# Linear attention: the input's normalisation on ScalarE, and the head mask product with a PSUM column as a broadcast tensor

## The chip, the cores and the metric

One core of one Trainium2 chip runs the kernel. The metric is the device time of one execution in microseconds. Engines are named as in the profile: PE (TensorE), DVE (VectorE), ACT (ScalarE), POOL (GpSimd), SP (SyncE); PEld is PE's loading of weights.

## The reference

The model has two layers, each with an attention and a feed-forward part, and each part is modulated by rows made from a condition. Only the first part of the first layer matters here, a linear attention on x of 8 batches x 512 tokens x 128:

```python
mod = (_silu(L0_c) @ L0_wmod).reshape(8, 6, 1, -1)
sa, ca, ga, sb, cb, gb = (mod[:, i] for i in range(6))
h = _layernorm(x) * (1 + ca) + sa
# _L0_attn_ref(h):
xn = _layer_norm(h, gamma, beta)
q, k, v = split(xn @ Wqkv)                      # 16 heads of 8
q = elu(q) + 1.0;  k = elu(k) + 1.0
kv = einsum('bhld,bhle->bhde', k, v)
out = einsum('bhld,bhde->bhle', q, kv) / (einsum('bhld,bhd->bhl', q, k.sum(axis=2)) + 1e-6)
x = x + ga * (h + out @ Wout)
h = _layernorm(x) * (1 + cb) + sb               # input of the next part
```

There are three layer norms per batch: of x (number 0), of h (number 1) and of the new x (number 2).

## The kernel before

All of x stays in SBUF as `X`, with 4 tiles of 128 tokens x 128 channels per batch (`TPB` = 4); `h` lies beside it. Every engine runs its own program, written by hand, over the batches: `by_batch` calls `step(b)` for b = -3 to 1 one after the other, then a hardware loop for b = 2, 3 and 4, then 5 to 9 one after the other. Semaphores order the engines; `exists(b)` leaves out batches that are not there. The engines work on different batches in one step: in step b the attention of batch b ends, batch b+1 is projected, batch b+2 is normalised a second time, and of batch b+3 the first statistics are taken. A step is as long as the slowest ring of waits among the engines.

The first normalisation of a batch: DVE takes the statistics of x (`measure_x`, lines 73 to 79), POOL the power -1/2 (`power`, L215). One step later DVE subtracts the mean and multiplies by the power, four tiles (`layer_norm_apply`, L85), then multiplies by the row 1 + ca (L447); POOL adds the row sa (`shift_h`, L220). This is `scale_h`.

The other two normalisations are done on ACT: DVE makes a shift of minus mean times power (`negative_shift`, L436), and ACT computes power * x + shift with scale and bias per partition (`normalise`, L281, four instructions): number 2 gives `h2`, number 1 gives `hn`. ACT's order in a step is hnT(b+1) (L298), the exponentials and copies of batch b+1 (L270 to L275), copies of batch b-2 (L286, L288), oT(b) (L304), a row of scores (L293), then h2(b-1) and hn(b+2).

PE's order in a step: keys times values of batch b (L355), transposes of hn(b+1) (L338), numerators of batch b (L362), which read `kv`, projections of batch b+1 (L344 and L346), transposes of h2(b-2) (L338), of o(b) (L383), the scores (L387), the output product (L392).

DVE's order in a step:

```python
keys_values(b)                # L461, L462: kv = kv_ps * head_mask; kv_ready
scale_h(b + 2)                # L85, L447: h_scaled
measure(2, b - 1)             # waits for x_ready from POOL's L234
outputs(b); measure_x(b + 3); measure(1, b + 2)
negative_shift(2, b - 1); features(b + 1)
# attn = attn_ps + h (L506); negative_shift(1, b + 2); modulation(b + 3) if b < -1
```

In `keys_values` the last 16 columns of `kv` are the mask times the column of key sums, which is read from PSUM as a scalar per partition (L462). POOL's order in a step: the two rows of h2(b-2) (L225, L227), `shift_h(b + 2)`, three powers, then the gate and the sum of batch b (L232, L234). A barrier of all engines ends the stage.

Of the kernel before, what the change touches and what calls it, by code (L numbers as in the profile page):

```python
# [8 lines left out]
ALU = mybir.AluOpType  # L9
ACT = mybir.ActivationFunctionType  # L10
AX = mybir.AxisListType
ds = bass.ds

P = 128
B, L, D = 8, 512, 128
TPB = L // P
# [65 lines left out]
def layer_norm_apply(dve, src, dst, mv, rstd):  # L82

    for c in range(TPB):
        ins = dve.tensor_scalar(dst(c), src(c), mv[:, c, 0:1], rstd[:, c:c + 1], ALU.subtract, ALU.mult)  # L85
    return ins
# [7 lines left out]
def attention0_phase(nc, ctx, m, dram):  # L94
# [4 lines left out]
    with ExitStack() as scope:  # L99
        def sb(name, shape, dt=F32):  # L100
# [26 lines left out]
        h2, h2T = sb("h2", [P, TPB, D]), sb("h2T", [P, L])  # L127
        s_row = sb("s_row", [ROUTES, L])
        names = ("c_loaded modh_in mod_in mod1_in x0_in x_in w_in c_exp_ready silu_ready silu0_ready modh_ps mod_ps mod_copied mod_ready mod0_stored mod1_stored bc_first_in bc_in setup_step ones_ready "
                 "measure0_step measure1_step measure2_step var0_ready var1_ready var2_ready rstd0_ready rstd1_ready rstd2_ready shift1_ready shift2_ready h_step h_scaled h_ready "  # L130
                 "hn_ready hnT_ps hnT_ready q_ps kvin_ps q_act k_act v_ready feat_ready kv_ps kv_ready num_ps den_step o_ready oT_ps oT_ready attn_ps attn_read attn_gated x_ready "
                 "h2_raw h2_scaled h2_ready h2_kept h2T_ps h2T_ready s_ps s_ready s_stored").split()
        S = {n: nc.alloc_semaphore("a_" + n) for n in names}
# [31 lines left out]
        def exists(b):  # L165
            return not isinstance(b, int) or 0 <= b < B
# [10 lines left out]
        with nc.Block() as block:  # L177
# [75 lines left out]
            @block.scalar  # L253
            def _(act):
                nc.scalar.preload_act_table_set("natural_log_exp_and_others")
                for name, dst in W_LOADS:
                    act.dma_start(dst, dram[name]).then_inc(S["w_in"], 16)
                act.wait_ge(S["c_loaded"], 16)
                nc.scalar.activation(c_exp[:, :], c_in[:, :], ACT.Exp, scale=-1.0).then_inc(S["c_exp_ready"], 1)
                for layer in range(2):  # L260
                    act.wait_ge(S["mod_ps"], layer + 1)
                    nc.scalar.copy(mod[:, layer, 0:4, :], ps[0:B, 2 * layer, :].rearrange("b (s d) -> b s d", d=D))
                    nc.scalar.copy(mod[:, layer, 4:6, :], ps[0:B, 2 * layer + 1, 0:2 * D].rearrange("b (s d) -> b s d", d=D)).then_inc(S["mod_copied"], 1)
                act.wait_ge(S["w_in"], 16 * len(W_LOADS))

                def features(b):

                    act.wait_ge(S["q_ps"], b + 1)
                    since(act, S["feat_ready"], b)
                    nc.scalar.activation(q_exp[:, :], ps[:, 1, :], ACT.Exp)  # L270
                    nc.scalar.activation(q_pos[:, :], ps[:, 1, :], ACT.Relu).then_inc(S["q_act"], 1)
                    act.wait_ge(S["kvin_ps"], b + 1)
                    nc.scalar.activation(k_exp[:, :, :], kvin[:, :, 0:D], ACT.Exp)
                    nc.scalar.activation(k_pos[:, :, :], kvin[:, :, 0:D], ACT.Relu).then_inc(S["k_act"], 1)
                    nc.scalar.copy(v1[:, :, 0:D], kvin[:, :, D:2 * D]).then_inc(S["v_ready"], 1)  # L275

                def normalise(k, b, src, dst, ready):

                    act.wait_ge(S[f"shift{k}_ready"], b + 1)
                    for c in range(TPB):  # L280
                        ins = nc.scalar.activation(dst[:, c, :], src(c), ACT.Identity, scale=rstd[k][:, c:c + 1], bias=shift[k][:, c:c + 1])  # L281
                    ins.then_inc(S[ready], 1)

                def keep(b):
                    act.wait_ge(S["h2_ready"], b + 1)
                    nc.scalar.copy(tiles(H, b), h2[:, :, :]).then_inc(S["h2_kept"], 1)  # L286
                    act.wait_ge(S["h2T_ps"], b + 1)
                    nc.scalar.copy(h2T[:, :], ps[:, 0, :]).then_inc(S["h2T_ready"], 1)  # L288

                def router_scores(b):  # L290
                    act.wait_ge(S["s_ps"], b + 1)
                    since(act, S["s_stored"], b * 16)
                    nc.scalar.copy(s_row[:, :], s_ps).then_inc(S["s_ready"], 1)  # L293

                def step(b):
                    if exists(b + 1):
                        act.wait_ge(S["hnT_ps"], b + 2)
                        nc.scalar.activation(hnT[:, :], ps[:, 0, :], ACT.Identity, bias=beta[:, 0:1], scale=gamma[:, 0:1]).then_inc(S["hnT_ready"], 1)  # L298
                        features(b + 1)
                    if exists(b - 2):  # L300
                        keep(b - 2)
                    if exists(b):
                        act.wait_ge(S["oT_ps"], b + 1)
                        nc.scalar.copy(oT[:, :], ps[:, 4, :]).then_inc(S["oT_ready"], 1)  # L304
                    if exists(b - 2) and not ending(b - 2):
                        router_scores(b - 2)
                    if exists(b - 1):
                        if exists(b - 2):
                            act.wait_ge(S["h2_kept"], b - 1)
                        normalise(2, b - 1, lambda c: X[:, ds((b - 1) * TPB + c, 1), :].rearrange("p c d -> p (c d)"), h2, "h2_raw")  # L310
                    if exists(b - 2) and ending(b - 2):
                        router_scores(b - 2)
                    if exists(b + 2):

                        since(act, S["hnT_ps"], b + 2)
                        normalise(1, b + 2, lambda c: h[:, ds((b + 2) * TPB + c, 1), :].rearrange("p c d -> p (c d)"), hn, "hn_ready")

                by_batch(act, step)

# [78 lines left out]
            def _(dve):  # L398
# [38 lines left out]

                def scale_h(b):

                    link = Chain(dve, S["h_step"], b)  # L440
                    dve.wait_ge(S["rstd0_ready"], b + 1)
                    link(layer_norm_apply(dve, lambda c: X[:, b * TPB + c, :], lambda c: h[:, b * TPB + c, :], mv[0], rstd[0]))
                    if isinstance(b, int) and b == 1:
                        dve.wait_ge(S["bc_first_in"], 32)
                    if isinstance(b, int) and b == 2:
                        dve.wait_ge(S["bc_in"], 16)
                    dve.tensor_tensor(tiles(h, b), tiles(h, b), bc(b, CA), ALU.mult).then_inc(S["h_scaled"], 1)  # L447
                    link.ends_at(1)

                def features(b):  # L450
                    since(dve, S["num_ps"], b)
# [5 lines left out]
                def keys_values(b):  # L457
                    if isinstance(b, int) and b == 0:
                        dve.wait_ge(S["w_in"], 16 * len(W_LOADS))
                    dve.wait_ge(S["kv_ps"], b + 1)  # L460
                    dve.tensor_tensor(kv[:, 0:D], kv_ps[:, 0:D], head_mask[:, 0:D], ALU.mult)  # L461
                    dve.tensor_scalar(kv[:, D:], head_mask[:, D:], kv_ps[:, D:D + 1], None, ALU.mult).then_inc(S["kv_ready"], 1)  # L462

                def outputs(b):
                    link = Chain(dve, S["den_step"], b * 2)
# [17 lines left out]
                def step(b):  # L483
                    if exists(b - 2) and ending(b - 2):
                        finish(b - 2)
                    if exists(b):
                        keys_values(b)
                    if exists(b + 2):
                        scale_h(b + 2)
                    if exists(b - 1):  # L490
                        dve.wait_ge(S["x_ready"], b)
                        measure(2, b - 1, lambda c: X[:, (b - 1) * TPB + c, :])
                    if exists(b):
                        outputs(b)
                    if exists(b + 3):
                        measure_x(b + 3)
                    if exists(b + 2):
                        dve.wait_ge(S["h_ready"], b + 3)
                        measure(1, b + 2, lambda c: h[:, (b + 2) * TPB + c, :])
                    if exists(b - 1):  # L500
                        negative_shift(2, b - 1)
                    if exists(b + 1):
                        features(b + 1)
                    if exists(b):
                        dve.wait_ge(S["attn_ps"], b + 1)
                        dve.tensor_tensor(attn[:, :, :], attn_ps, tiles(h, b), ALU.add).then_inc(S["attn_read"], 1)  # L506
                    if exists(b + 2):
                        negative_shift(1, b + 2)
                    if isinstance(b, int) and b < -1:
                        modulation(b + 3)  # L510
# [2189 lines left out]
```

## Time and profile before

| | us |
|---|---|
| median of 3 runs | 1590.36 (1583.77 to 1590.97) |
| the profiled execution, its own time | 1581.66 |
| its span, first to last instruction | 1579.9 |
| busy: PE, DVE, ACT, POOL | 1322.3, 1187.7, 1043.1, 887.2 |
| the linear attention | from 0 to about 149 of the span |

The numbers in the rows further down are microseconds from the start of the span. A row of the timeline gives start, duration, engine, line, operation and tiles, the count of instructions that it merges, and in brackets the idle time of that engine just before and what ended it.

### The profile page before, as it was taken

The numbers are of one execution on the slowest core, as the hardware profiler recorded it, in microseconds if no ns is written. First come the engines' busy times: TensorE is split into PE (matmuls) and PEld (weight loads), VectorE is DVE, ScalarE is ACT, GpSimd is POOL, SyncE is SP. The second block draws the span as 40 slices with busy tenths as digits, with TensorE's granted clock in tenths as the row PEclk, the third lists the DMA queues.
The fourth block names the chain that finished last, engine by engine and source line by source line (L and its number), as shares of the span: only waits on it lengthen the run. The fifth ranks groups of instructions, "written<-read, shape, count | busy, mean of one in ns | idle before, by whom it ended". The sixth has DMA issues, their size and how long they took to land. (4 is left out here: it accounts for less than half of the span.)

```text
span 1579.9 us, 30646 instructions
## 1 busy us (share of the span) xinstructions
PE 1322.3 (84%) x9681; PEld 947.6 (60%) x9681; DVE 1187.7 (75%) x3641; ACT 1043.1 (66%) x2268; POOL 887.2 (56%) x591
## 2 busy tenths in 40 slices
PE   4674899989996799896998888866888888888887
PEld 2552466656665477674444445454777777777776
DVE  5984677757765888953356666756999999999996
ACT  3563677767775244432667676615988888888885
POOL 2663243334333133332334343417999999999997
PEclk7996999989998779986899999976999999999999
DMA  8001000000000100001323222200000000000000
GB/s 262 1 1 68 1 1 2 2 3 2 1 2 28 34 21 28 0 1 62 108 87 100 82 67 67 68 1 1 5 5 6 3 5 5 3 5 3 5 5 9
DMA packets 32741, 45.77 MB, mean 29 GB/s; under 512 B 4916, under 2 KB 23988, under 8 KB 32248
## 3 DMA queue, kind: packets, MB, share of 16 engines
q1 hardware_dynamic: 31480, 43.98, 8.6%
q8 instruction: 59, 0.97, 0.3%
q10 hardware_dynamic: 1152, 0.41, 0.1%
q14 instruction: 50, 0.41, 0.1%
HBM read 42.04 MB, written 2.34 MB: 28 GB/s over the span
## 5 line engine op out<-in xcount | busy, mean ns | idle before, releaser
L2311 POOL TENSOR_TENSOR e_pair<-e_ex 128x1024 f32<-128x1024 f32 x256 | 480.7, 1920 | 14.5 <-ACT e_ex L2346 14.5
L2520 DVE SCALAR_TENSOR_TENSOR e_share<-e_pair,e_best,e_ps 128x1024 f32<-128x1024 f32 x256 | 320.8, 1273 | 4.3 <-ACT e_ps L2354 3.5
L2354 ACT ACTIVATE e_ps<-e_pair,e_norm 128x1024 f32<-128x1024 f32 x256 | 281.8, 1116 | 53.9 <-DVE e_share L2520 33.5
L2429 PE MATMUL e_ps<-ident,e_share 128*128 128x128 f32 x2048 | 253.3, 275 | 16.0 <-DVE e_share L2520 14.1
L2429 PEld LDWEIGHTS e_ps<-ident,e_share 128*128 128x128 f32 x2048 | 229.1, 141 | 40.4 <-DVE e_share L2520 22.9
L662 POOL TENSOR_TENSOR b_prob<-b_prob,b_rec 128x1024 f32<-128x1024 f32 x64 | 121.3, 1895 | 211.9 <-DVE b_rec L901 211.9
L680 ACT ACTIVATE b_prob<-b_ps,b_nmax 128x256 f32<-128x256 f32 x256 | 117.6, 472 | 3.0 <-DVE b_nmax L895 2.9
L1706 POOL TENSOR_TENSOR d_decay<-d_grow,d_hide 128x512 f32<-128x512 f32 x64 | 82.9, 1308 | 46.3 <-DMA d_grow<-router_scores 46.2
L895 DVE TENSOR_REDUCE b_nmax<-b_ps 128x4 f32<-128x1024 f32 x64 | 77.9, 1217 | 34.5 <-PE b_ps L819 26.2
L1750 ACT ACTIVATE d_decay<-d_decay,d_nsum 128x128 f32<-128x128 f32 x256 | 80.3, 390 | 4.9 <-POOL d_decay L1706 4.9
L1095 POOL TENSOR_TENSOR c_prob<-c_prob,c_rec 128x1024 f32<-128x1024 f32 x16 | 30.3, 1894 | 90.0 <-DVE c_rec L1452 90.0
L774 PE MATMUL b_ps<-b_xnT,w_qkv_l_rows 128*128 128x512 f32 x128 | 69.3, 632 | 10.9 <-ACT b_xnT L702 3.4
L847 PEld LDWEIGHTS b_ps<-b_probT,b_V 128*64 128x64 f32 x1024 | 55.7, 138 | 37.2 <-ACT b_probT L687 22.8
L1784 ACT COPY d_zT<-d_ps 128x512 f32<-128x512 f32 x64 | 37.4, 586 | 55.5 <-PE d_ps L1874 55.5
L829 PE MATMUL b_ps<-ident,b_prob 128*128 128x128 f32 x512 | 71.5, 284 | 2.8 <-DVE b_probT L907 2.0
L847 PE MATMUL b_ps<-b_probT,b_V 128*64 128x128 f32 x1024 | 71.2, 282 | 2.8 <-ACT b_oT L692 2.8
L1903 PE MATMUL d_ps<-d_zT,d_hT 128*128 128x512 f32 x128 | 72.7, 653 | 0.0
L1874 PE MATMUL d_ps<-d_hT,d_qk 128*128 128x512 f32 x128 | 67.9, 646 | 2.4 <-ACT d_zT L1784 1.4
L829 PEld LDWEIGHTS b_ps<-ident,b_prob 128*128 128x128 f32 x512 | 56.4, 143 | 15.2 <-issue 8.5
L2439 PE MATMUL e_ps<-up_rows,e_wT 128*128 128x128 f32 x512 | 62.5, 275 | 1.3 <-DVE e_wT L2526 1.3
L2439 PEld LDWEIGHTS e_ps<-up_rows,e_wT 128*128 128x128 f32 x512 | 59.7, 192 | 1.6 <-DVE e_wT L2526 1.6
L1698 POOL TENSOR_TENSOR d_rstd<-d_var,mhalf 128x4 f32<-128x4 f32 x16 | 16.3, 1018 | 75.2 <-DVE d_var L79 75.2
(350 smaller groups left out, 3082.5 us busy)
## 6 DMA issues: line engine op xcount, KB each, us to landing
d_grow<-router_scores SPq DMA_DIRECT2D x32, 512.0 KB, 3.9
c_score<-token_scores SPq DMA_DIRECT2D x8, 512.0 KB, 3.7
d_eT<-router_scores SPq DMA_DIRECT2D x64, 64.0 KB, 3.0
BC<-mod_rows SPq DMA_DIRECT2D x1, 2560.0 KB, 8.9
BC<-mod_rows SPq DMA_DIRECT2D x1, 2304.0 KB, 10.0
X<-in_x SPq DMA_DIRECT2D x8, 256.0 KB, 7.1
out<-e_y SPq DMA_DIRECT2D x32, 64.0 KB, 1.5
e_wq_rows<-in_e_wq SPq DMA_DIRECT2D x1, 1024.0 KB, 7.7
```

The costliest lines, as they stand in the source:

```text
L662: nc.gpsimd.tensor_tensor(prob[:, g % 2, :, :], prob[:, g % 2, :, :], rec[:, g % 2, :].unsqueeze(2).to_broadcast([P, HPG, KSPAN]), ALU.mul ...
L680: ins = nc.scalar.activation(prob[:, g % 2, hh, :], sim_bank(g)[:, hh, :], ACT.Exp, bias=nmax[:, g % 2, hh:hh + 1], accum_out=total[:, g % ...
L829: ins = nc.tensor.transpose(probT_ps[:, hh * 2 + blk, :], prob[:, g % 2, hh, blk * P:(blk + 1) * P], ident[:, :])
L847: ins = nc.tensor.matmul(av_ps[odd * DH:(odd + 1) * DH, head // 2, :], V[:, par, c + blk, head * DH:(head + 1) * DH], probT[:, g % 2, hh * ...
L895: dve.tensor_reduce(nmax[:, g % 2, :], sim_bank(g), AX.X, ALU.max, negate=True).then_inc(S["max_ready"], 1)
L1706: nc.gpsimd.tensor_tensor(decay[:, k % 4, :, :], grow[:, c % 2, group(hf), :], hide[:, :].unsqueeze(1).to_broadcast([P, HALF, P]), ALU.add ...
L1750: ins = nc.scalar.activation(decay[:, k % 4, hh, :], decay[:, k % 4, hh, :], ACT.Exp, bias=nsum[:, par, c * G_HEADS + head:c * G_HEADS + h ...
L2311: nc.gpsimd.tensor_tensor(pair[:, h % PAIR_SLOTS, :].rearrange("p (i j) -> p i j", j=NKEYS), ex[:, c % 2, 0, h, :].unsqueeze(2).to_broadca ...
L2354: nc.scalar.activation(scaled_ps(h), pair[:, h % PAIR_SLOTS, :], ACT.Copy, scale=norm[:, c % 2, h:h + 1]).then_inc(S["share_ready"], 1)
L2429: ins = nc.tensor.matmul(g_ps[:, e, :], share[:, h % SHARE_SLOTS, e * P:(e + 1) * P], ident[:, :], is_transpose=True, start=(h == 0 and e ...
L2439: ins = nc.tensor.matmul(up_ps, wT[:, e, :], up[:, e, :], start=(e == 0), stop=(e == EB - 1), skip_group_check=True)
L2520: dve.scalar_tensor_tensor(out=share[:, h % SHARE_SLOTS, :], in0=pair[:, h % PAIR_SLOTS, :], scalar=best[:, c % 2, h, TOPK - 1:TOPK], in1= ...
```

## The change

Number 0 is now normalised as the other two. DVE makes a shift for it in step b, for batch b+3, and ACT does `normalise(0, b + 3)` between h2(b-1) and hn(b+2), writing to `h`. DVE's `scale_h(b + 2)` in the next step waits for that (`h_raw`) and only multiplies by the row. The scalar form of the mask's last 16 columns becomes a product of two tensors, of which the first is the PSUM column with its element repeated 16 times. The arguments of `normalise` change their order, and its target is now a function.

```diff
-                def normalise(k, b, src, dst, ready):
+                def normalise(k, b, src, ready, dst):
                     act.wait_ge(S[f"shift{k}_ready"], b + 1)
                     for c in range(TPB):
-                        ins = nc.scalar.activation(dst[:, c, :], src(c), ACT.Identity, scale=rstd[k][:, c:c + 1], bias=shift[k][:, c:c + 1])
+                        ins = nc.scalar.activation(dst(c), src(c), ACT.Identity, scale=rstd[k][:, c:c + 1], bias=shift[k][:, c:c + 1])
...
                     if exists(b - 2) and ending(b - 2):
                         router_scores(b - 2)
+                    if exists(b + 3):
+                        normalise(0, b + 3, lambda c: X[:, ds((b + 3) * TPB + c, 1), :].rearrange("p c d -> p (c d)"),
+                                  "h_raw", lambda c: h[:, ds((b + 3) * TPB + c, 1), :].rearrange("p c d -> p (c d)"))
                     if exists(b + 2):
                         since(act, S["hnT_ps"], b + 2)
...
                 def scale_h(b):
-                    link = Chain(dve, S["h_step"], b)
-                    dve.wait_ge(S["rstd0_ready"], b + 1)
-                    link(layer_norm_apply(dve, lambda c: X[:, b * TPB + c, :], lambda c: h[:, b * TPB + c, :], mv[0], rstd[0]))
+                    dve.wait_ge(S["h_raw"], b + 1)
...
                     dve.tensor_tensor(tiles(h, b), tiles(h, b), bc(b, CA), ALU.mult).then_inc(S["h_scaled"], 1)
-                    link.ends_at(1)
...
-                    dve.tensor_scalar(kv[:, D:], head_mask[:, D:], kv_ps[:, D:D + 1], None, ALU.mult).then_inc(S["kv_ready"], 1)
+                    dve.tensor_tensor(kv[:, D:], kv_ps[:, D:D + 1].to_broadcast([P, LIN_HEADS]), head_mask[:, D:], ALU.mult).then_inc(S["kv_ready"], 1)
...
                     if exists(b - 1):
                         negative_shift(2, b - 1)
+                    if exists(b + 3):
+                        negative_shift(0, b + 3)
                     if exists(b + 1):
                         features(b + 1)
```

## Rows read from the trace of the kernel before

**Rows 1.** Windows: the stage and one loop step.

```profile
core 0: us, PE busy (x) PEld busy (x) DVE busy (x) ACT busy (x) POOL busy (x), PEclk, DMA share, GB/s
0.00:149.00 149.00, 90.57 (x394) 60.66 (x394) 104.62 (x414) 73.68 (x150) 73.39 (x65) 0.83 0.22 70
...
82.00:96.00 14.00, 10.12 (x51) 7.66 (x50) 12.92 (x49) 8.82 (x19) 9.77 (x9) 0.88 0.00 0
```

**Rows 2.** Timeline of DVE, loop step 4, and the next step's L462.

```profile
82.61 0.63 DVE L462 TENSOR_SCALAR a_kv<-a_head_mask,a_ps 128x16 f32<-128x16 f32 x1
83.16 3.09 DVE L85 TENSOR_SCALAR a_h<-X,a_mv,a_rstd  x4
86.41 1.51 DVE L447 TENSOR_TENSOR a_h<-a_h,BC  x1 [0.16 <-DVE a_h L85]
...
96.58 0.63 DVE L462 TENSOR_SCALAR a_kv<-a_head_mask,a_ps 128x16 f32<-128x16 f32 x1
```

**Rows 3.** Timeline of POOL in the same step.

```profile
81.95 1.26 POOL L232 TENSOR_TENSOR a_attn<-a_attn,BC 128x512 f32<-128x512 f32 x1 [0.53 <-DVE a_attn L506]
83.41 1.27 POOL L234 TENSOR_TENSOR X<-X,a_attn 128x512 f32 x1 [0.20 <-POOL a_attn L232]
```

**Rows 4.** Timeline of DVE where POOL is idle: batch 0, and step 5.

```profile
12.82 1.12 DVE L85 TENSOR_SCALAR a_h<-X,a_mv,a_rstd 128x128 f32<-128x128 f32 x4
...
101.33 0.69 DVE L447 TENSOR_TENSOR a_h<-a_h,BC 128x512 f32<-128x512 f32 x1
```

**Rows 5.** ACT's waits from 56 to 97.6 (total, times, longest); ACT's timeline behind the loop.

```profile
ACT a_h L281 <- DVE a_shift L436: 0.5, 2, 0.4
ACT a_hn L281 <- DVE a_shift L436: 0.5, 3, 0.2
...
95.92 1.65 ACT L281 ACTIVATE a_hn<-a_h,a_shift,a_rstd 128x128 f32 x4 [0.17 <-DVE a_shift L436]
...
107.43 1.64 ACT L281 ACTIVATE a_h<-X,a_shift,a_rstd 128x128 f32<-128x128 f32 x4
108.98 1.63 ACT L281 ACTIVATE a_hn<-a_h,a_shift,a_rstd 128x128 f32<-128x128 f32 x4
```

**Rows 6.** Timeline of the steps ahead of the loop, several engines.

```profile
11.52 1.27 POOL L215 TENSOR_TENSOR a_rstd<-a_var,mhalf 128x4 f32<-128x4 f32 x1 [10.66 <-DMA a_head_mask<-in_head_mask]
...
18.25 0.17 DVE L79 TENSOR_SCALAR a_var<-a_mv 128x4 f32<-128x4 f32 x1
...
19.81 1.65 ACT L281 ACTIVATE a_hn<-a_h,a_shift,a_rstd 128x128 f32<-128x128 f32 x4 [6.65 <-DVE a_shift L436]
...
30.12 0.69 DVE L455 SCALAR_TENSOR_TENSOR a_kf<-a_k_exp,a_k_pos 128x512 f32<-128x512 f32 x1 [2.65 <-ACT a_k_pos L274]
...
30.98 1.65 ACT L281 ACTIVATE a_hn<-a_h,a_shift,a_rstd 128x128 f32<-128x128 f32 x4 [0.41 <-DVE a_shift L436]
...
42.50 1.65 ACT L281 ACTIVATE a_hn<-a_h,a_shift,a_rstd 128x128 f32<-128x128 f32 x4 [2.10 <-DVE a_shift L436]
...
43.75 1.33 POOL L234 TENSOR_TENSOR X<-X,a_attn 128x512 f32<-128x512 f32 x1
...
46.33 0.29 DVE L73 BATCH_NORM_STATS2 a_stats<-X 128x6 f32<-128x128 f32 x1
...
52.24 1.65 ACT L281 ACTIVATE a_h<-X,a_shift,a_rstd 128x128 f32<-128x128 f32 x4 [1.58 <-DVE a_shift L436]
...
54.17 1.65 ACT L281 ACTIVATE a_hn<-a_h,a_shift,a_rstd 128x128 f32<-128x128 f32 x4 [0.29 <-DVE a_shift L436]
```

**Rows 7.** Timeline of PE: projections, numerators and transposes at either clock.

```profile
25.42 3.54 PE L346 MATMUL a_ps<-a_wqkv,a_hnT 128*128 128x256 f32 x8
...
33.59 2.13 PE L362 MATMUL a_ps<-a_kv,a_qf 128*128 128x144 f32 x8
...
44.69 1.15 PE L362 MATMUL a_ps<-a_kv,a_qf 128*128 128x144 f32 x8
...
46.68 1.89 PE L346 MATMUL a_ps<-a_wqkv,a_hnT 128*128 128x256 f32 x8
...
69.69 1.11 PE L338 MATMUL a_ps<-ident,a_hn 128*128 128x128 f32 x4 [1.29 <-ACT a_hn L281]
```

More of the change, by code:

```diff
@@ L129, in attention0_phase @@
         names = ("c_loaded modh_in mod_in mod1_in x0_in x_in w_in c_exp_ready silu_ready silu0_ready modh_ps mod_ps mod_copied mod_ready mod0_stored mod1_stored bc_first_in bc_in setup_step ones_ready "
-                 "measure0_step measure1_step measure2_step var0_ready var1_ready var2_ready rstd0_ready rstd1_ready rstd2_ready shift1_ready shift2_ready h_step h_scaled h_ready "
+                 "measure0_step measure1_step measure2_step var0_ready var1_ready var2_ready rstd0_ready rstd1_ready rstd2_ready shift0_ready shift1_ready shift2_ready h_raw h_scaled h_ready "
                  "hn_ready hnT_ps hnT_ready q_ps kvin_ps q_act k_act v_ready feat_ready kv_ps kv_ready num_ps den_step o_ready oT_ps oT_ready attn_ps attn_read attn_gated x_ready "
@@ L309, in step @@
                             act.wait_ge(S["h2_kept"], b - 1)
-                        normalise(2, b - 1, lambda c: X[:, ds((b - 1) * TPB + c, 1), :].rearrange("p c d -> p (c d)"), h2, "h2_raw")
+                        normalise(2, b - 1, lambda c: X[:, ds((b - 1) * TPB + c, 1), :].rearrange("p c d -> p (c d)"), "h2_raw", lambda c: h2[:, c, :])
                     if exists(b - 2) and ending(b - 2):
                         router_scores(b - 2)
+                    if exists(b + 3):
+                        normalise(0, b + 3, lambda c: X[:, ds((b + 3) * TPB + c, 1), :].rearrange("p c d -> p (c d)"),
+                                  "h_raw", lambda c: h[:, ds((b + 3) * TPB + c, 1), :].rearrange("p c d -> p (c d)"))
                     if exists(b + 2):
                         since(act, S["hnT_ps"], b + 2)
-                        normalise(1, b + 2, lambda c: h[:, ds((b + 2) * TPB + c, 1), :].rearrange("p c d -> p (c d)"), hn, "hn_ready")
+                        normalise(1, b + 2, lambda c: h[:, ds((b + 2) * TPB + c, 1), :].rearrange("p c d -> p (c d)"), "hn_ready", lambda c: hn[:, c, :])
                 by_batch(act, step)
```

## The prediction

> **What bounds the kernel now.** I read the page first, then the windows of the first stage, then the timelines of DVE, POOL, ACT and PE one after the other over the same batch, and last ACT's waits. The edit touches only the linear attention, the first 149 us of the span; the other 1,431 us run the same instructions, behind a barrier. What the chain at the end of the profile shows (GpSimd's products, much later) is therefore no help: the worth of the edit is how much earlier or later this stage ends.
>
> In the stage DVE is the busiest engine, and in a loop step it is nearly full: 12.92 of 14.00 us, ACT 8.82 [rows 1]. A loop step on DVE is 13.97 us, from one L462 to the next [rows 2]. In it the four L85 instructions (the normalising of the next tile but one) take from 83.16 to 86.41 with the wait behind them, 3.25 us, where the same four take 1.12 us when POOL is idle [rows 2, 4]. L462 takes 0.63 us for 16 columns. Laid beside POOL's timeline, L462 ends when POOL's L232 ends (83.24 against 83.21), and L85 goes on across L234 [rows 3]: DVE stands while POOL works. So far the change looks like a gain of some 2.5 us a step.
>
> The reader should now look at ACT. Between the first and the last of the loop steps (hn of batch 3 at 54.17, of batch 6 at 95.92) there are three passes in 41.75 us, 13.92 each [rows 5, 6]. ACT waits for DVE's shift five times in them, 0.5 + 0.5 us in all: a third of a microsecond a pass. Everything else that ACT waits for there comes from PE, and PE gets it from ACT: hn -> transposes -> hnT -> projections -> exponentials -> copies -> h2 -> hn of the next batch. The pass after the loop proves it: from 95.92 to 108.98 ACT needs 13.06 us, and neither of its two L281 groups there waits for DVE [rows 5]. So two loops of nearly one length run side by side: DVE's at 13.97 and the ACT-PE ring at 13.1 to 13.5. 8.82 us busy hides that the ring has no slack, since ACT's idle time lies inside it.
>
> **The change part by part.**
>
> Removed from DVE: four L85 a batch, and the wait behind them. Added to DVE: one small instruction of 128x4 a batch for the shift (the nearest row is L79, 0.17 us [rows 6]). Added to ACT: four more L281 a batch, and they are placed ahead of hn, that is inside the ring. Back to back, one group of four costs from 107.43 to 108.98, 1.55 us [rows 5].
>
> *The three loop passes.* The ring is 13.92 less the DVE waits. 1.0 us of waits in three passes is 0.34 each, and each of them also broke the overlap of one group with the last (1.65 long, 1.55 when back to back), 0.1 x 5 / 3 = 0.17 more. So 13.92 - 0.34 - 0.17 = 13.4, plus 1.55 = 14.95 against 13.92: +1.0 a pass, +3.0 in three. Bounds: from 13.06 + 1.55 = 14.6 (+2.1 in three) to the full 1.55 if no wait shrinks (+4.65). I take 3.0, as it comes from the same passes.
>
> *Where DVE's gain goes.* L462's successor does the same 16 columns. Its price lies between nothing and the 0.63 us of now; as L462 ends just when POOL's instruction does, I take most of it for a wait and 0.2 for the rest, so kv is ready about 0.4 us earlier. PE's numerators that wait for kv stand in PE's queue behind the transposes of hn, which wait 1.29 us for ACT [rows 7]; that covers it. If that cover were gone it would be 0.4 us a step at most. L447, which followed L85, now follows L462 and waits for ACT's raw h; behind it on DVE stand the sums of squares of batch b-1, the outputs, and two measures. Raw h of batch b+2 is finished just ahead of hn, about when kv is due. L447 then meets POOL's L232 or L234 and waits up to one POOL instruction (1.27 us), as it did before (1.51 with POOL, 0.69 without) [rows 2 to 4]; and the statistics of x must wait for L234 to end. In the step of the rows: L447 could start at 82.85, gets in when L232 ends at 83.21, and ends at 83.90; L234 then runs until 85.17, and the statistics start there instead of at 87.92. A DVE step left to itself would be 13.97 - 2.7 = 11.3 us against the ring's 14.95, and this play of over 3 us absorbs all of it.
>
> Where POOL is idle, the four tiles cost 1.12 us on DVE [rows 4] and 1.55 on ACT [rows 5]; where POOL works, DVE needs 3.09 [rows 2]. The Trainium skill, ScalarE: Activation LUTs, section Rules for kernel authors, speaks against the change: adds and multiplies are to be done on VectorE and not on ScalarE. The rows agree with it only where POOL is idle; by the rule the edit costs 0.43 us a batch there, and by mine it costs more, since the tiles go into the ring.
>
> *The start.* Shift 0 of batch 0 waits for POOL's power, which waits for the last weight until 11.52 [rows 6]. Queued behind that wait on DVE is now the first modulation, which ran before it: some 1.8 us later, and with it the broadcast loads of the modulation rows. Their readers are DVE steps that have 2.65 us of idle time before L455 at 30.12 [rows 6], so nothing; without that cover, up to 1.8 us. The statistics of batch 0's h end at 18.42, and hn(0) waited until 19.81 for its power and shift. ACT's raw h of batch 1 can start at about 18.6 and takes 1.55: hn(0) starts at 20.2, +0.4. In the next step ACT had 0.41 us of waiting ahead of hn(1) at 30.98: -0.4 - 0.1 + 1.55, together +1.45. One step on, ACT waited 2.10 us ahead of hn(2) at 42.50, so that raw h fits in; but what it waits for hangs on the ring too and is late by the same 1.45. Then h2(0) at 52.24 waited 1.58 and hn(3) 0.29. If DVE's shift were not late, hn(3) would be 1.45 - 1.58 + 1.55 - 0.29 = 1.1 late. But the sums of squares at 46.33 began 1.25 us after L234 at 43.75 had ended (45.08); L234 comes 1.45 later and can be held up by L447 for 0.65 more: 0.2 to 0.85 late. So hn(3) is 1.1 to 1.9 late; I take 1.9, the upper end, as L447 will fall on L232 there.
>
> *The end.* In the steps after the loop no raw h is left for ACT. DVE loses four more L85, hidden behind the same ring (L281 at 107.43 and 108.98 wait for nothing), so this part is only moved.
>
> Sum: 1.9 + 3.0 = +4.9 us; by the bounds +3.2 to +6.6. The profiled execution took 1581.66 us (span 1579.9): 1586.6. It lay 8.7 us below the median of the runs shown, 1590.36, so against that median it is 1595.3. I say 1595.
>
> **TensorE's clock.** Each step's transposes and numerators run at the lower of the two levels now: numerators 2.13 us in the slow stretch, 1.15 at the higher one, and the granted clock of a loop step is 0.88 [rows 1, 7]. Before each slow stretch PE had waited for hn; with raw h in front of hn it waits longer still, so I expect the slow stretch to stay. If it went, a pass would lose about 1.5 us (0.98 in the numerators, and about half of the transposes' 1.11); if it reached through the key and value projection, 3.54 - 1.89 = 1.65 more [rows 7].
>
> **The rivals.**
> 1. *DVE sets the pace after all.* Then three loop steps fall from 13.97 to 11.3: -8 us, 1582.4. For it: DVE is full, and the instructions that stand longest behind POOL go. Against it: the pass of 13.06 us in which ACT waits for no DVE. It needs a ring of at most 11.3 with the added 1.55 inside; faster by 0.5% needs that in all three steps. A rule of the Trainium skill stands for it, SBUF — State Buffer, section Who interferes with whom: a VectorE instruction in a two-port mode, tensor_scalar among them, and GpSimd block each other for a whole instruction. L85 beside L234 agrees; by the rule alone the blocked time goes, and one would forecast this rival, though the same section has a tensor_tensor with both inputs in SBUF, as L447 is, block too.
> 2. *Slower: the clock.* PE's longer wait for hn makes the slow stretch outlast the projections: 1.65 a pass, in three loop passes +5.0 on top of 4.9: about +10, 1600.3. It decides from two of the three passes on. For it: PE's idle time rises by 1 us a pass. Against: 0.88 over a step leaves a quarter of it at the lower level, no more than the transposes and numerators need [rows 1, 7].
> 3. *Nothing.* PE stays at the higher level in the loop: -1.5 x 3 takes back what ACT adds: +0.4, 1590.8. For it: the numerators at 44.69, just ahead of the loop, ran at the higher level. Against it: those at 33.59 did not, and all of the loop's granted clock is 0.88 [rows 1, 7].
>
> **How the numbers follow.** A difference of 0.5%, 8 us, is about what a measurement of this kernel can tell from no change; the three runs of before spread over 7.2. Chances: forecast 0.56, rival 1 0.12, rival 2 0.15, rival 3 0.17. Of rival 1 0.11 falls below -8 and 0.01 within; of rival 2 0.13 lies above +8; the forecast with the spread of the runs gives 0.09 above. Faster 0.11, within 0.67, slower 0.22. The range leaves out rival 1 (0.12) and what lies beyond rival 2 (some 0.07): 1584 to 1602. The forecast's own bounds, +3.2 to +6.6, are 1593.6 to 1597.0; the spread of the runs comes on top.
>
> **What would show it.** Right: the three passes on ACT from hn(3) to hn(6) take about 44.8 instead of 41.75; DVE shows idle time of 2 us or more in each loop step; no wait of L281 for a shift remains in the loop; L462's successor takes 0.3 us or less; the stage ends about 5 us later. Wrong: loop steps below 13.9 us, hn still waiting for a shift, or a granted clock in the loop far from 0.88.

## The result, and the profile after

The changed kernel takes 1601.86 us (median of 4 runs, 1591.78 to 1607.56) against 1587.38 of the kernel before (4 runs beside it, 1583.77 to 1590.97): a ratio of 1.0094, 95% interval 1.0053 to 1.0136. It is slower by more than the 0.5% that a measurement can tell, where no telling difference was forecast. Its profiled execution took 1591.78 us, 10.1 more than that of before.

The windows show where DVE's work went. First the whole stage, then two loop passes, as in [rows 1]; columns as there.

```profile
core 0: us, PE busy (x) PEld busy (x) DVE busy (x) ACT busy (x) POOL busy (x), PEclk, DMA share, GB/s
0.00:153.30 153.30, 89.56 (x394) 60.80 (x394) 85.80 (x390) 85.23 (x182) 75.06 (x65) 0.82 0.21 68
70.38:85.03 14.65, 10.81 (x48) 8.68 (x48) 9.33 (x46) 10.12 (x24) 9.85 (x8) 0.77 0.00 0
85.03:98.45 13.42, 8.48 (x48) 6.16 (x48) 9.80 (x47) 10.12 (x23) 10.52 (x10) 0.99 0.00 0
```

In the first of these passes DVE's busy time is down from 12.92 to 9.33 us, ACT's is up from 8.82 to 10.12, and the pass takes 14.65 us in place of 13.92: the idle time that DVE won does not shorten it. The second took 13.42, and in it PE was granted nearly the full 2.4 GHz (0.99). With the pass ahead of these two, 14.95, the three loop passes take 43.02 us against 41.75. ACT's timeline over the same stretch answers to [rows 5]:

```profile
52.33 3.18 ACT L281 ACTIVATE a_h<-X,a_shift,a_rstd 128x128 f32<-128x128 f32 x8 [0.64 <-DVE a_shift L439]
55.43 1.63 ACT L281 ACTIVATE a_hn<-a_h,a_shift,a_rstd 128x128 f32<-128x128 f32 x4
...
70.38 1.63 ACT L281 ACTIVATE a_hn<-a_h,a_shift,a_rstd 128x128 f32 x4
73.21 0.78 ACT L298 ACTIVATE a_hnT<-a_ps,beta,gamma 128x512 f32<-128x512 f32 x1 [1.21 <-PE a_ps L341]
76.06 0.60 ACT L270 ACTIVATE a_q_exp<-a_ps 128x512 f32<-128x512 f32 x1 [2.06 <-PE a_ps L347]
...
98.45 1.63 ACT L281 ACTIVATE a_hn<-a_h,a_shift,a_rstd 128x128 f32 x4
```

Eight L281 (h2, then raw h) now run back to back in front of hn, and no wait for a shift is left inside the loop. The loop passes begin at 55.43 (before: 54.17) and end at 98.45 (95.92). The first transposes of the next stage begin 4.3 us late (157.23 against 152.91). So far this is the mechanism of the prediction.

The larger part of the loss lies more than 1,000 us later, in the experts stage of the second layer. For each tile of 128 tokens POOL makes products there (`e_pair`), ACT scales them (`e_ps`), DVE picks from them (`e_share`), and POOL adds the last term to the output (`e_y`). POOL is full and finishes a tile of tokens (L2316 before, L2318 after) every 15.4 us. These are two of POOL's tiles before and three after:

```profile
1309.10 0.44 POOL L2316 TENSOR_TENSOR e_y<-e_y,X 128x128 f32<-128x128 f32 x1
1324.48 0.45 POOL L2316 TENSOR_TENSOR e_y<-e_y,X 128x128 f32<-128x128 f32 x1
```
```profile
1326.95 0.46 POOL L2318 TENSOR_TENSOR e_y<-e_y,X 128x128 f32<-128x128 f32 x1
1342.59 1.92 POOL L2313 TENSOR_TENSOR e_pair<-e_ex 128x1024 f32<-128x1024 f32 x1 [1.89 <-DVE e_share L2522]
1344.46 0.46 POOL L2318 TENSOR_TENSOR e_y<-e_y,X 128x128 f32<-128x128 f32 x1
1359.85 0.47 POOL L2318 TENSOR_TENSOR e_y<-e_y,X 128x128 f32<-128x128 f32 x1
```

Before, all 28 steady intervals are 15.4 us. After, four of them are 16.1, 17.5, 17.2 and 17.4, each four tiles behind the last, which is one pass of the hardware loop of this stage (four tiles a pass). They add 6.6 us; the drain at the end adds 1.8 more. From the first e_pair to the start of the last e_y the stage took 501.4 us before and 509.7 after. None of its source lines was touched. In this execution the stages between were 2.5 us shorter than before (the first e_pair is at 1077.5 against 1075.7), so that 4.3 less 2.5, and 8.3, make the 10.1.

In the long interval POOL waits for DVE. DVE's timeline there, after and then before (both from the end of the same MAX8 group):

```profile
1334.61 0.83 DVE L2487 MAX8 e_ps<-e_ex 128x8 f32<-128x32 f32 x8
1337.43 1.28 DVE L2522 SCALAR_TENSOR_TENSOR e_share<-e_pair,e_best,e_ps 128x1024 f32<-128x1024 f32 x1 [1.98 <-ACT e_ps L2356]
1338.62 0.31 DVE L2497 TENSOR_TENSOR e_cand<-e_top,e_ps 128x64 f32<-128x64 f32 x2
1339.84 0.29 DVE L2497 TENSOR_TENSOR e_cand<-e_top,e_ps 128x32 f32<-128x32 f32 x2 [0.91 <-issue]
```
```profile
1326.93 0.83 DVE L2485 MAX8 e_ps<-e_ex 128x8 f32<-128x32 f32 x8
1327.67 1.26 DVE L2520 SCALAR_TENSOR_TENSOR e_share<-e_pair,e_best,e_ps 128x1024 f32<-128x1024 f32 x1
1328.85 0.51 DVE L2495 TENSOR_TENSOR e_cand<-e_top,e_ps 128x64 f32<-128x64 f32 x4
```

DVE stands for 1.98 us, and once more for 0.91 between four like instructions of one line, where the view names only "issue". The first wait is put down to ACT's e_ps. The next rows, ACT in the same place of either kernel (after, then before), show that this is not what DVE waited for:

```profile
1336.19 1.12 ACT L2356 ACTIVATE e_ps<-e_pair,e_norm 128x1024 f32<-128x1024 f32 x1
```
```profile
1328.45 2.16 ACT L2354 ACTIVATE e_ps<-e_pair,e_norm 128x1024 f32<-128x1024 f32 x2
```

In the kernel before, the same e_share on DVE began at 1327.67, 0.8 us ahead of that ACT instruction, so it does not need it: ACT works one product ahead of DVE here. What else is different is seen in the DMA view of 1320 to 1350, after:

```profile
GB/s 0 0 0 0 0 0 0 0 0 0 0 87 0 0 0 0 11 0 0 0 11 0 0 0 11 0 0 11 0 0 0 0 0 0 86 1 0 0 0 0
...
q14 instruction: 4, 0.03, 0.4%
```

Each figure is a slice of 0.75 us: the 87 and 86 are the stores of e_y, and the four 11s, at 1332, 1335, 1338 and 1340, are one packet each of about 8 KB on the queue by which engines fetch their instructions. The same view of the kernel before has no such row. Over 1190 to 1460 it is 1 packet before and 22 after:

```profile
q14 instruction: 1, 0.01, 0.0%
```
```profile
q14 instruction: 22, 0.18, 0.2%
```

The change makes DVE's program 17 instructions shorter and ACT's 29 longer, as compiled. DVE's share of the experts loop, 271 instructions, is the same code, but it begins 17 instructions earlier. By the Trainium skill, Perfetto Trace Analysis, section The 4-stage abstract model, an instruction has 64 bytes; by an estimate from that, a packet of 8 KB holds 128. No row shows that size by itself, but experiments 1 to 3 and 9 move DVE by parts and by the whole of 128.

### The profile page after: what moved, and what is told of

Its sections match the earlier page's. It is cut to its first block and busy times, and to the rows that moved or that the text cites. A ratio compares the mean times of both kernels' runs of the same rounds, so it can differ in the third digit from the quotient of the medians.

```text
span 1590.0 us, 30672 instructions
## 1 busy us (share of the span) xinstructions
PE 1316.0 (83%) x9681; PEld 942.5 (59%) x9681; DVE 1167.7 (73%) x3617; ACT 1055.4 (66%) x2300; POOL 888.8 (56%) x591
```

## The experiments

Theory A: DVE's loop now lies over one more of the pieces in which instructions are fetched, so that pieces are fetched anew in each pass, and DVE waits for them. Rival B: ACT's longer program does it. Rival C: the phase in which the stage is entered, or the clock. Theory E: the linear-attention stage is set by the ring ACT - PE - ACT, and the raw h costs what no wait in that ring hides. Ratios are to runs of the kernel before on the same chip, with 95% intervals; "light stage" is the start of the first L774 of the stage behind the linear attention (its line in the kernel before), "experts" the time from the first e_pair to the start of the last e_y, both of the profiled execution. Unused columns filled by memset, and waits already met, change nothing that is computed.

| kernel | ratio | interval | light stage | experts |
|---|---|---|---|---|
| before | 1 | | 154.9 | 501.4 |
| after | 1.0094 | 1.0053 to 1.0136 | 159.2 | 509.7 |
| 1: after, 17 on DVE | 1.0054 | 1.0024 to 1.0084 | 162.3 | 501.4 |
| 2: before, 111 on DVE | 1.0041 | 1.0010 to 1.0071 | 154.1 | 509.4 |
| 3: after, 128 on DVE | 1.0077 | 1.0043 to 1.0111 | 161.3 | 509.8 |
| 4: mask product alone | 0.9985 | 0.9952 to 1.0017 | 155.9 | 501.2 |
| 5: raw h behind hn | 0.9992 | 0.9965 to 1.0020 | 153.7 | 501.4 |
| 6: raw h behind hnT | 1.0003 | 0.9972 to 1.0035 | 155.4 | 501.1 |
| 7: before, 14 on ACT | 1.0021 | 0.9995 to 1.0048 | 155.3 | 501.4 |
| 8: after, 17 DVE, 50 ACT | 1.0041 | 1.0014 to 1.0067 | 162.7 | 501.4 |
| 9: after, 64 on DVE | 1.0051 | 1.0022 to 1.0080 | 159.9 | 501.2 |
| 10: before, 29 on ACT | 1.0020 | 0.9987 to 1.0053 | 156.1 | 501.2 |
| 11: 5, two moves more | 0.9983 | 0.9957 to 1.0008 | 151.4 | 501.4 |

**1. DVE's old place.** On the kernel after:

```diff
+                for i in range(17):
+                    dve.memset(fill[:, i:i + 1], 0.0)
                 setup = Chain(dve, S["setup_step"])
```

> The kernel after, with 17 one-column memsets put ahead of DVE's first instruction, in its idle 5.3 us at the start, so that everything that DVE runs behind the linear-attention stage stands at the place in its program that it had before the change. Theory A (the experts stage lost its 8.3 us because DVE's program became 17 instructions shorter and its loop then lies differently over the 8 KB pieces in which instructions are fetched): all intervals between experts tiles return to 15.4 us, no fetches on q14 inside the experts loop, the experts stage takes about 504 us; what is left is the linear-attention stage, 1.8 to 4.3 us, so the ratio to the kernel before is 1.001 to 1.003. Rival B (ACT's program, longer by about 29, is what shifted): nothing changes, 1.009. Rival C (the phase of the engines or the clock at entry to the stage): nothing changes either, 1.009.

All 28 steady intervals are 15.4 us again, and no DVE wait is left between 1190 and 1460. The experts stage has its 501.4 us. A is borne out, B and C fall for this stage. The ratio, 1.0054, is above what I had expected: in this execution the linear-attention stage cost 7.4 us, not 1.8 to 4.3.

**2. The new place without the change.** On the kernel before, 80 memsets at the start of DVE's program and 31 behind its `by_batch`.

> The kernel before, with 111 one-column memsets on DVE where it idles (80 ahead of its first instruction, 31 behind its last of the linear-attention stage): 111 is 128 less 17, so behind the stage DVE's program stands, within the pieces of 128 instructions, where the change had put it, while no work of the kernel changes. Theory A: three or four of the intervals between experts tiles at a turn of the loop grow from 15.4 to about 17.3 us, q14 carries about 5 more packets a pass, and the time is 6 to 8.5 us over the kernel before, 1.004 to 1.0055. Rivals B and C: no difference, 1.000 within 0.001.

The change's work is absent, and its stall is there: intervals of 15.9, 17.3, 17.4 and 17.2 us, and these waits of DVE from 1190 to 1460 (total, times, longest):

```profile
DVE e_share L2525 <- ACT e_ps L2359: 8.2, 4, 2.1
DVE e_cand L2500 <- issue: 2.7, 4, 0.7
```

The kernel after has 8.3 and 2.8 in the same rows. Some 2.7 us a pass on DVE become 8.0 us of the stage and 1.0041 of the whole, 6.5 us.

**3. A whole piece.** On the kernel after, 80 and 48 memsets.

> The kernel after, with 128 such memsets on DVE (80 ahead of its first instruction, 48 behind its last of the stage): one whole piece of 128 instructions. Theory A: the place within the pieces is that of the kernel after, so the long intervals and the fetches stay, 1.008 to 1.010. If instead any lengthening of DVE's program cures it, or if the first experiment worked by a change of timing and not of place, the intervals go back to 15.4 us and the ratio is 1.001 to 1.003. Under B and C: 1.009, as the kernel after.

The stall stays: 16.1, 17.7, 17.3, 17.3 us. Moving DVE by 17 cures it, moving it by 128 does not. It is the place modulo 128 that counts, and not the length or the delay at the start.

**4. The mask product alone.**

```diff
-dve.tensor_scalar(kv[:, D:], head_mask[:, D:], kv_ps[:, D:D + 1], None, ALU.mult)
+dve.tensor_tensor(kv[:, D:], kv_ps[:, D:D + 1].to_broadcast([P, LIN_HEADS]), head_mask[:, D:], ALU.mult)
```

> The kernel before with the head mask product alone changed (the PSUM column as broadcast tensor). It is one instruction for one of 0.02 us difference at most, once a block, and DVE's program keeps its length. Theory A: 1.000 within 0.001, experts intervals all 15.4 us. Rival D (the mask product is what costs something in the linear-attention stage): the stage ends 1 us or more later.

No difference. Its DVE timeline shows where the 0.5 us of [rows 2] go:

```profile
83.45 0.16 DVE L462 TENSOR_TENSOR a_kv<-a_ps,a_head_mask 128x16 f32<-128x16 f32 x1
83.53 3.30 DVE L85 TENSOR_SCALAR a_h<-X,a_mv,a_rstd  x4
86.99 1.75 DVE L447 TENSOR_TENSOR a_h<-a_h,BC  x1 [0.16 <-DVE a_h L85]
```

L462 no longer stands behind POOL, but L85 behind it does, for 3.30 us instead of 3.09, and L447 for 1.75 instead of 1.51. From the start of L462 to the end of L447 it is 5.29 us; before, 5.31.

**5. Raw h behind hn.** DVE padded by 17; on ACT:

```diff
-                    if exists(b + 3):
-                        normalise(0, b + 3, ..., "h_raw", ...)
                     if exists(b + 2):
                         since(act, S["hnT_ps"], b + 2)
                         normalise(1, b + 2, ..., "hn_ready", ...)
+                    if exists(b + 3):
+                        normalise(0, b + 3, ..., "h_raw", ...)
```

> The kernel after with the raw h of block b+3 issued on ACT behind hn of block b+2 instead of ahead of it, and with the 17 memsets that restore DVE's place. The raw h then runs while PE transposes hn, where ACT waits about 0.4 to 0.75 us in the kernel after. Theory E (the ring ACT - PE - ACT sets the linear-attention stage, and the raw h costs what of its 1.6 us no wait hides): a pass takes 14.2 to 14.6 us in the place of 14.9 to 15.9, and hn of the last block starts 1 to 3 us earlier than in the first experiment (115.9 us there, 109.0 us in the kernel before). Rival: ACT is no link of the ring and the stage stays as long as in the first experiment. Experts intervals: 15.4 us throughout. Ratio 1.002 to 1.005.

```profile
80.81 1.65 ACT L282 ACTIVATE a_hn<-a_h,a_shift,a_rstd 128x128 f32 x4
82.36 1.64 ACT L282 ACTIVATE a_h<-X,a_shift,a_rstd  x4
83.91 0.76 ACT L299 ACTIVATE a_hnT<-a_ps,beta,gamma 128x512 f32<-128x512 f32 x1
```

ACT runs raw h while PE transposes hn; hnT then follows without a wait. A pass takes 13.4 us (67.44, 80.81, 94.17, 107.58), less than expected and less than the 13.92 before; it is the 13.4 that the prediction works out for the ring without the waits for DVE. hn of the last block starts at 107.6 (first experiment: 115.9). Near the granted clock of before, 0.88, a pass takes 14.8 to 15.0 us with raw h ahead of hn (0.88 and 0.89), and 13.4 with raw h behind it (0.87). Where the clock was at 0.99 or 1.00 the order made no such difference: 13.4 and 13.5 ahead, 13.2 and 13.4 behind. E is borne out, and with 1 against 5 (equal length of both programs) the ring alone is worth about 0.6%.

**6. Raw h behind hnT,** in the wait for the projection; `scale_h` on DVE moves behind `measure(2, b - 1)`.

> The same, but the raw h of block b+2 is issued on ACT between the copy hnT of block b+1 and the exponentials, where ACT waits 1.3 to 2.85 us for the projection in the kernel after; the scaling of it on DVE moves behind the norm of block b-1. Theory E: the wait hides the 1.6 us of raw h wholly or nearly, a pass takes 13.5 to 14.2 us (13.9 in the kernel before), hn of the last block starts at 107 to 111 us, and the kernel takes 0.998 to 1.002 of the kernel before. Rival: the 1.6 us count in full wherever ACT runs them, as ACT's sum sets the pace: passes of 14.9 us or more and 1.004 or more. It is also the version that may be faster than both kernels. Experts intervals 15.4 us.

Passes of 13.5 to 13.8 us, hn of the last block at 109.05, ratio 1.0003: as E expects. It is no gain over the kernel before.

**7. ACT's place in the kernel before.** 29 waits already met, ahead of ACT's first step.

> The kernel before, with 29 waits that are already met put on ACT in its idle 6.65 us ahead of the first hn: behind that, ACT's program stands where the change had put it, DVE's where it was. Theory A (DVE's place alone made the long intervals of the experts stage): all experts intervals stay 15.4 us and the time is that of the kernel before, 1.000 within 0.002. Rival B (ACT's place has a share, in the experts stage or by way of the lower clock of the heavy stage that the first and third experiments showed): 1.003 or more.

Experts 501.4, the ratio 1.0021 with an interval that holds 1. Two waits went into one instruction, so ACT was moved by 14 and not by 29; the tenth experiment mends this.

**8. Both places.** 17 memsets on DVE and 99 waits on ACT.

> The kernel after with DVE's 17 memsets and with 99 waits already met on ACT (99 and the 29 of the change are 128), in its idle 4.9 us ahead of the copy of the modulation: both engines' programs stand, within the pieces of 128 instructions, where they stood before the change, and only the linear-attention stage differs. If the first experiment's extra time over the linear-attention stage came from ACT's place, this one takes 1.003 to 1.004 (4 to 7 us for the stage); if it came from a lower clock that follows the later entry into the stages behind, or from chance, 1.005 or more, as the first experiment.

The 99 waits made 50 instructions, so ACT stood at neither place. What it shows is that with ACT moved by 50 more, the kernel costs about what the first experiment did: 1.0041, stage 7.8 us late (1.0 of it already at the first hn, behind those waits), experts 501.4.

**9. Half a piece.** 64 memsets ahead of DVE's first instruction.

> The kernel after with 64 one-column memsets on DVE ahead of its first instruction: half a piece of 128 instructions, so that DVE's program stands neither where it was before the change (17 would do that) nor where the change had put it. DVE's part of the experts loop has 271 instructions, and lies over three pieces of 128 from most starting places and over four from 14 of the 128. Theory A, sharpened (what costs the time is that the change put the loop over four pieces): this place has three, so all experts intervals are 15.4 us, the fetches in the experts loop go, and the time is that of the first experiment, 1.003 to 1.006. If only the old place is good, or if the fetches follow from something else that the change did, the intervals at the loop's turn are 16 to 17.5 us as in the kernel after, 1.007 to 1.010.

All steady intervals 15.4 us, 2 fetches between 1190 and 1460, ratio 1.0051. The old place is not special; the new one is. This fits a loop of 271 that lies over four pieces of 128 from few starting places and over three from most.

**10. ACT by 29.** As 7, with 58 waits, on the kernel before.

> The kernel before with 58 waits already met on ACT in its idle 6.65 us ahead of the first hn. Two of them go into one instruction, so these are the 29 instructions that the change added (in the seventh experiment the 29 waits made 14, and in the eighth the 99 made 50). Theory A: experts intervals 15.4 us, the time 1.000 within 0.002; the fetches in the light stage fall from 16 to about 12, as in the kernel after, which moves nothing there, as that stage took 346 us with either. Rival B (ACT's place costs something in the stages behind): 1.003 or more.

Experts 501.2; fetches in the light stage 12 as expected (16 before), and that stage took about a microsecond less: from its first L774 to the last product L847 345.1 us, 346.3 before. That says nothing for the fetches, as the second and the fourth kernel, with 16 each, took 344.5 and 346.5 there. B is not borne out, although 1.0020 with its interval does not exclude a few microseconds.

**11. What the change could be worth.** On the fifth kernel:

```diff
-                    if exists(b - 2) and not ending(b - 2):
-                        router_scores(b - 2)
                     if exists(b - 1): ... normalise(2, b - 1, ...)   # ACT
-                    if exists(b - 2) and ending(b - 2):
+                    if exists(b - 2):
                         router_scores(b - 2)
...
                     if exists(b): outputs(b)                         # DVE
+                    if exists(b - 1): negative_shift(2, b - 1)
```

> The fifth kernel (raw h behind hn on ACT) with two moves more: ACT copies the row of scores behind the normalising of h2 instead of ahead of it, and DVE makes the shift of h2 behind the outputs instead of behind the two measures, so that h2's normalising is not kept waiting for it. In the fifth kernel ACT waits 0.7 us a pass for the scores (2.7 us in four). Theory E (the ring ACT - PE - ACT sets the stage): that wait goes under the 1.64 us of h2, a pass takes 12.7 to 13.1 us in the place of 13.4, hn of the last block starts 2 to 3.5 us earlier than the fifth kernel's 107.6, and the ratio to the kernel before is 0.995 to 0.999. Rival: another wait of the same length takes its place (the shift of hn on DVE, which the fifth kernel already waits 0.24 us for in two of three passes): passes of 13.3 us or more, and no change against the fifth kernel.

ACT's waits from 53 to 107 (total, times, longest):

```profile
ACT a_q_exp L271 <- PE a_ps L346: 6.7, 4, 2.1
ACT a_hn L282 <- DVE a_shift L440: 5.1, 5, 1.6
```

The wait for the scores is gone, and one for hn's shift on DVE stands in its place: passes of 13.4 us, as the rival had it; the 12.7 to 13.1 expected by E did not come. Only the steps around the loop are shorter (hn of the last block 106.23, light stage 3.5 us ahead of before). The ratio, 0.9983, is the lowest here, but its interval holds 1: no version that is measurably faster than the kernel before was found.

## Why the prediction was wrong

**The step that failed** is in the first paragraph: "the other 1,431 us run the same instructions, behind a barrier", so that the edit was worth only "how much earlier or later this stage ends". They run the same instructions, but from another place in DVE's program, and in the experts stage that costs 8.3 us of the profile. Alone (experiment 2) it is 6.5 us, a ratio of 1.0041. The kernels that have the stage's loss alone (1, 8 and 9) give 1.0054, 1.0041 and 1.0051, 6.5 to 8.6 us; both together 12 to 15 (experiment 3 and the kernel after). Within these intervals the two losses add up, each of them about as large as what a measurement can tell, the sum well above it. That 1601.86 lies close to rival 2's 1600.3, and just inside the range, is luck: the distance to 1595 is about what the experts stage lost, to which the prediction gave nothing.

**Loop passes.** Predicted 14.95 each. Five kernels here have this order on ACT (after, 1, 3, 8, 9). Their three passes take 43.02, 45.67, 45.67, 45.80 and 43.09 us, 14.9 a pass on the mean. The seven passes with a granted clock of 0.88 or 0.89, as it was before, took 14.8 to 15.0: there the sum is right. The others are not alike: 14.9 at 0.83, 14.65 twice at 0.77, 15.9 to 16.0 three times at 0.79, and 13.4 and 13.5 at 0.99 and 1.00 (what rival 3 describes, at its price of 1.5 us). The kernel after had one of the short ones, so that its three passes cost 1.3 us more than before and not 3.0, less than the lower bound of 2.1. A long one is seen in the first experiment, where the projections of the next block fell into the slow stretch (what rival 2 describes, in one pass of three):

```profile
72.40 1.12 PE L342 MATMUL a_ps<-ident,a_hn 128*128 128x128 f32 x4 [3.39 <-ACT a_hn L282]
73.31 2.13 PE L366 MATMUL a_ps<-a_kv,a_qf 128*128 128x144 f32 x8
75.23 1.92 PE L348 MATMUL a_ps<-a_hnT,a_wqkv 128*128 128x512 f32 x2
76.94 2.39 PE L350 MATMUL a_ps<-a_wqkv,a_hnT 128*128 128x256 f32 x8
```

PE had waited 3.39 us for hn, against 1.29 in [rows 7], and then L350 took 2.39 where it takes 1.89 at the higher level. The longer wait alone does not decide this, as rival 2 has it: in the kernel after, PE waited the same 3.39 us (until 72.06), and the same product took 1.89; in the tenth experiment, with ACT's order of before, it waited 1.38 (until 96.91), and the product took 2.52. What moves the slow stretch is open. In the kernel after the granted clock was not the 0.88 announced for each step, but 0.89, 0.77 and 0.99 in the three.

**The start.** Predicted +1.9 at hn(3). After +1.3, experiments 1, 3 and 9 +1.7, +2.3 and +1.9: the size is about right (1.1 to 1.9 was worked out), the way to it only in part. hn(1) was to be 1.45 late and came 0.28 late in the kernel after, 31.26 against 30.98; most of the delay arose behind it.

**The end** was to be only moved. The pass behind the loop, 13.06 us before, took 14.39, 14.35 and 14.35 in after, 1 and 9 (13.22 and 13.23 in 3 and 8). ACT has no raw h in it; its wait for the projection of q is longer, 2.85 us in the kernel after against 1.92. The long ones have a granted clock of 0.76, the others 0.87, and the tenth experiment, with the work of the kernel before, has one of 14.57 at 0.77: that it comes from the edit is not shown. So the stage's sum is +4.3 in the kernel after by the profile, and +7.4, +6.4 and +5.0 in 1, 3 and 9, against +4.9. That the kernel after comes so close is in part luck: 1.3 at the start, 1.3 in the loop and 1.3 behind it stand where 1.9, 3.0 and nothing were forecast.

**L462's successor** takes 0.16 or 0.17 us, DVE idles 3.6 to 5.3 us a pass, L281 waits for no shift in the loop: right. That the mask product alone brings nothing is experiment 4.

**Rivals.** DVE did not set the pace in the kernel after. In the kernel before, DVE's step is the longer of the two loops, as the prediction's 13.97 against 13.4 has it: in the tenth experiment, whose work is that of before, a loop pass with a granted clock of 1.00 still took 13.97 us. What was missing among the rivals was one by which code that isn't touched changes its time. The Trainium skill, Runtime: NRT & Kernel Launch, section Instruction fetch mechanics, has one: a taken branch to a target outside the part of the program that the engine holds forces a fetch before work goes on. The traces agree, with a price: five packets a pass and 2.7 us of DVE's time at each turn. The page holds that the blocks have 16 KiB; here 70 packets on q14 carried 0.57 MB, about 8 KB each (59 on q8, 0.97 MB, have 16), and for this queue the measurement decides. It puts the store of most engines at 512 instructions, by an estimate four such pieces. Why a loop that lies over four is then fetched anew, and one over three is not, was not measured here.

## What to carry to other kernels

Ask of an added instruction on a ring not how long it is but where in its engine's order it stands: the same 1.55 us made a pass a microsecond longer than before ahead of hn, at the clock of before, and half a microsecond shorter than before behind it, where the engine waited anyway. An edit also moves all code behind it on its engine: before a difference under 1% is put down to the work that was edited, compare the instruction-fetch packets of each later loop, before and after, and pad the engine's program to its old place. Two small losses of different origin can make one that is measurable; an experiment that has each alone tells them apart.

## What the hardware showed that was not expected

A loop on DVE of 271 instructions runs, once loaded, without a fetch from two of the three places tried (modulo 128), and with about five fetches of 8 KB a pass from one, with stalls that the profile puts down to another engine's semaphore or to "issue".

Apart from the change, the heavy attention stage (first L1231 to last L1338 of the kernel before) took 215 to 219 us in five of the thirteen profiles and 225 to 228 in the other eight, experiment 4 among these, which differs from the kernel before by one small instruction. The granted clock from 521 to 737 was 0.86 in the kernel before and 0.80 in experiment 4, but 0.88 in experiment 10, which is among the eight: its mean does not sort them. What decides it was not tried; it is larger than most differences in the table, which is why ratios over many runs stand there.
